# Adding and measuring the L1 sums by halves of 392 columns, and taking six turns of the row maxima one step later

**Profiler page.** How to read it: one execution, slowest core, us unless ns; L and a number is a source line. 1 busy time by engine, 2 the same in 40 slices (tenths; PEclk the granted TensorE clock), 3 DMA queues, 4 the chain that set the end, 5 groups by cost and what they waited for, 6 DMA issues and landing times.

```text
span 245.2 us, 4371 instructions; the slowest of 8 cores (243.5 to 245.2 us)
## 1 busy us (share of the span) xinstructions
PE 210.5 (86%) x1620; PEld 99.8 (41%) x1620; DVE 185.7 (76%) x488; ACT 153.4 (63%) x216; POOL 32.6 (13%) x39
## 2 busy tenths in 40 slices
PE   0299999999886797787899998997999999998942
PEld 0196445454675495364333333332333333321210
DVE  4556788848288588999997898979999889822635
ACT  2486813856562573642686776764886768888852
POOL 7000000000030922320000000003000300005530
PEclk9999999999999999999999999999999999999985
DMA  6930009973000037303031000340000200002101
GB/s 159 281 93 1 3 5 137 138 117 57 0 4 2 33 117 171 77 1 135 0 99 37 2 0 5 87 118 3 0 2 6 66 3 0 2 6 66 67 3 66
DMA packets 7169, 13.29 MB, mean 54 GB/s; under 512 B 2380, under 2 KB 5388, under 8 KB 7020
## 3 DMA queue, kind: packets, MB, share of 16 engines
q1 hardware_dynamic: 7148, 13.01, 22.8%
HBM read 7.67 MB, written 2.45 MB: 41 GB/s over the span
## 4 chain that ended last, share of the span: by engine, by line
PE 59%; DVE 24%; DMA 6%; issue 5%; ACT 4%; SPq 1%; DVEq 0%; ACTq 0%
PE ps L1155 24%; PE ps L1256 13%; PE ps L1051 7%; DVE arena L1709 5%; DVE arena L1705 5%; DMA par<-par_in 3%; PE ps L1098 2%; PE ps L1251 2%; PE ps L1149 2%; PE ps L1018 2%; DVE arena L1653 2%; DMA q_dram<-arena 2%; PE ps L1009 1%; DMA arena<-k_dram 1%; DVE arena L1829 1%
## 5 line engine op out<-in xcount | busy, mean ns | idle before, releaser
L937 ACT ACTIVATE arena<-ps,exp_scale 128x768 f32<-128x768 f32 (+1 forms) x96 | 83.8, 914 | 32.6 <-PE ps L1155 31.9
L1709 DVE TENSOR_REDUCE arena<-ps 128x1 f32<-128x392 f32 x164 | 83.5, 558 | 11.4 <-PE ps L1155 11.1
L1155 PE MATMUL ps<-arena 128*128 128x392 f16 (+2 forms) x384 | 79.2, 331 | 4.2 <-DVE arena L1705 1.9
L1155 PEld LDWEIGHTS ps<-arena 128*128 128x128 f16 x384 | 31.7, 98 | 62.1 <-DVE arena L1709 27.9
L1256 PE MATMUL ps<-arena 128*32 128x400 f32 (+1 forms) x384 | 41.4, 504 | 0.7 <-ACT arena L937 0.7
L818 ACT ACTIVATE arena<-ps,arena 128x784 int16<-128x784 f32 x16 | 14.5, 914 | 11.2 <-PE ps L1083 10.9
L1009 PE MATMUL ps<-par 128*128 128x128 f32 x114 | 17.5, 295 | 2.7 <-DVE tot L1417 1.8
L1083 PE MATMUL ps<-arena 96*128 96x392 f16 x96 | 17.4, 329 | 0.7 <-ACT arena L818 0.3
L1009 PEld LDWEIGHTS ps<-par 128*128 128x128 f32 x114 | 15.1, 201 | 6.0 <-DVE tot L1417 2.2
L676 POOL TENSOR_TENSOR arena<-arena 128x784 f32<-128x784 f32 x3 | 5.6, 1859 | 85.4 <-DMA arena<-den_dram 85.4
L1705 DVE TENSOR_REDUCE arena<-ps 128x2 f32<-128x784 f32 x18 | 16.3, 961 | 0.5 <-PE ps L1155 0.5
(11 more groups left out here) (183 smaller groups left out, 238.5 us busy)
## 6 DMA issues: line engine op xcount, KB each, us to landing
arena<-arena SPq DMA_DIRECT2D x32, 84.2 KB, 2.6
arena<-k_dram SPq DMA_DIRECT2D x6, 196.0 KB
arena<-q_dram SPq DMA_DIRECT2D x3, 392.0 KB
arena<-den_dram SPq DMA_DIRECT2D x12, 98.0 KB, 2.3
arena<-w_in SPq DMA_DIRECT2D x1, 1152.0 KB, 12.4
x<-x_in SPq DMA_DIRECT2D x2, 392.0 KB, 4.8
q_dram<-arena SPq DMA_DIRECT2D x4, 196.0 KB, 2.4
k_dram<-arena SPq DMA_DIRECT2D x4, 196.0 KB, 2.4
```

The lines of the kernel that those rows point to most:

```text
L937: nc.scalar.activation(probs[f % 2][:, 2 * pair:2 * pair + 2, 0:Q_COLS[c]], two(bank, Q_COLS[c]), ACT.Exp, scale=exp_scale[:, 0:1]).then_i ...
L1155: return nc.tensor.matmul(to[0:rows, :], stationary, moving, start=start, stop=stop)
L1709: v.tensor_reduce(mx[img % 2][:, c, unit:unit + 1], ps[:, max_bank(n + c), 0:CH], AX.X, ALU.max).then_inc(s_max_taken, 1)
```

**Starting point.**

| | before |
|---|---|
| median of three runs | 247.09 us |
| the profiled execution | 247.04 us |
| its span on the slowest core | 245.2 us (cores: 243.5 to 245.2) |
| TensorE matmul busy | 210.5 us (86%), 1620 instructions |
| VectorE busy | 185.7 us (76%), 488 instructions |
| ScalarE busy | 153.4 us (63%), 216 instructions |
| GpSimd busy | 32.6 us (13%) |
| chain that ended last | PE 59%, DVE 24%, DMA 6%, issue 5%, ACT 4% |

**Reference program.**

```python
x = x + L0(_gn(x))
x = x + L1(_gn(x))
x = x + L2(_gn(x))
x = x + L3(_gn(x))

# L1: four groups of 16 input channels, weights quantised to 2 bits
psum_p = vconv(xg_t, wq_p)          # positive weights
psum_n = vconv(xg_t, wq_n)          # negative weights
out_p = sum(lsq(psum_p, s_p, -128, 127), axis=0)   # round, clip, scale, add the groups
out_n = sum(lsq(psum_n, s_n, -128, 127), axis=0)
return out_p - out_n

# L2
y = einsum('bchw,vw->bchv', x, Wx)
out = einsum('bchv,kh->bckv', y, Wy)

# L3, with xs the normed tokens
attn = softmax(einsum('bihk,bjhk->bijh', q, k) * DK ** 0.5, axis=2)
h = einsum('bjhk,bijh->bihk', v, attn)
h = h @ w_out.T + b_out
h = h * sigmoid(h) + xs
```

**Patch.** The sums of each half now signal their own completion. The add takes one half at a time and is followed at once by that half's statistics; the second half's call also aggregates. In the first pair the two halves stand before the third and the fourth clipping of the second pair. The counts that others wait for are doubled. In L3 the turns of halves 1 to 6 come one step later; those of halves 0 and 7 stay.

```diff
         def turn_at(half):
-            return half_end(half) + 1
+            return half_end(half) + (1 if half == 0 else 2)
...
-        TURNS = {turn_at(half) + (half == 2 * B - 1): half for half in range(2 * B)}
+        TURNS = {turn_at(half): half for half in range(2 * B)}
...
-            pool.wait_ge(s_x_l1, NP)
+            pool.wait_ge(s_x_l1, 2 * NP)
...
-            act.wait_ge(s_x_l1, NP)
+            act.wait_ge(s_x_l1, 2 * NP)
...
-                if end == SUM_STEPS:
-                    last.then_inc(s_l1_summed, 1)
+                last.then_inc(s_l1_summed, 1)
...
                     if q == 0:
-                        pe.wait_ge(s_x_l1, 1)
+                        pe.wait_ge(s_x_l1, 2)
...
-                    pe.wait_ge(s_x_l1, NP)
+                    pe.wait_ge(s_x_l1, 2 * NP)
...
-                    if (p, u) == (1, 2):
-                        add_sums(0)
-                    if (p, u) == (1, 3):
-                        stats(0)
+                    if p == 1 and u in (2, 3):
+                        add_sums(0, u - 2)
...
-            def add_sums(p):
-                dve.wait_ge(s_l1_summed, p + 1)
-                v.scalar_tensor_tensor(halves(xp(p)), two(4 + 2 * p), sps_back[:, 0:1], halves(xp(p)),
+            def add_sums(p, c):
+                dve.wait_ge(s_l1_summed, 2 * p + c + 1)
+                half = xp(p)[:, c * CH:(c + 1) * CH]
+                v.scalar_tensor_tensor(half, ps[:, 4 + 2 * p + c, 0:CH], sps_back[:, 0:1], half,
                                        ALU.mult, ALU.add).then_inc(s_x_l1, 1)
-                dve.wait_ge(s_x_l1, p + 1)
+                dve.wait_ge(s_x_l1, 2 * p + c + 1)
+                last = v.bn_stats(bn4[:, p, c, :], half)
+                if c == 1:
+                    link(last)
+                    link(v.bn_aggr(mv[:, p, :], bn4[:, p, :, :].rearrange("p a b -> p (a b)")))
...
-            add_sums(1)
-            stats(1)
+            for c in range(2):
+                add_sums(1, c)
```

**Predicted.** The prediction took a chain alternating between VectorE and TensorE as the first bound, then, in the ring, TensorE with VectorE close behind. It summed 247.1 - 0.95 (front) - 1.2 (ring) = 244.9 us, range 243.7 to 246.4.

**Effect.** Change in run time: -1.0%.

The changed kernel takes 244.29 us (median of four runs, 244.12 to 245.18) against 247.15 us: a ratio of 0.9896, 95% interval 0.9881 to 0.991, so 2.86 us less by the medians and 2.6 us by the ratio. The forecast was 244.9 us, within 243.7 to 246.4.

The account below looks back on a forecast made before the run.

Parts of the forecast that it names:

- The ring brings 1.2 us of the 3.0 us that TensorE waited for the join: Ring of L3: with six turns one step later, TensorE works while VectorE joins; about 1.2 us of 3.0 gained.
- The later transfer of the maxima has six steps or more before it is needed: Ring of L3: moving the maxima's transfer later was taken to leave six steps or more before its use.
- No work is removed: Ring: the work stays and VectorE has only a few per cent of slack, so only about 1.2 us was taken.
- The first pair brings about 0.45 us: Front, first pair: normalised input about 1.0 us earlier; about 0.45 us of TensorE's 0.91 us wait arrives.
- the clipping as the bound: Front: second pair's sums need the last clipping, its rounding ending at 62.28 regardless; they start near 62.75 instead of 63.2.
- In the second pair the first of the two adds of L2 starts about 0.5 us earlier: Front, second pair: halves free VectorE near 69, L1149's first bank already full; first add about 0.5 us earlier.
- The later turns could starve VectorE: Ring rival: transpose behind two score matmuls, some 0.3 us at each of six turns; 248.0 us; slower given 0.06.
- The sum: Whole kernel: 247.1 us less 0.95 for the front and 1.2 for the ring gives 244.9 us.
- front term: Both pairs before the ring: the halves of sums and statistics keep 0.9 to 1.0 us, entered as 0.95.

**Why the forecast of the time held, and where its sum did not.**

The main cause of the measured gain is a collision in the ring of L3 that the later turns removed by accident, and that the forecast had not seen. That the time came out within 0.6 us of the 244.9 us forecast is in good part luck, as an unforeseen gain met an overrated one. Before, GpSimd's multiply of the first image's heads (1.85 us) fell on VectorE's join of the maxima on seven of eight cores, and one small instruction of the join, 12 columns wide, took 1.2 to 1.7 us in place of 0.17, with TensorE waiting behind it. With only a wait added that starts the multiply after the join, the kernel took 245.31 us against 247.46 (ratio 0.9928), and the second image of the ring 30.9 us in place of about 32.1. With only the turn of half 3 one step later, one turn of the six, it took 245.23 us: the transfer of that half's maxima stands ahead of the multiply's inputs in the queue. With the multiply pushed onto another join in the changed kernel, the ratio to the kernel before went from 0.9896 to 0.9958 (246.11 us against 247.14), and each core's ring from 120.8 us to 122.4.

Point by point:

- **The ring brings 1.2 us of the 3.0 us that TensorE waited for the join.** The mechanism that was given, TensorE filling another bank while VectorE joins, is real and worth 1.0 us: with the collision gone and no turn moved, the ring takes 121.8 us, with the turns as well 120.8. Each of the three images between the marks got 0.3 us shorter, and each held one turn of an odd half (1, 3, 5), before which TensorE had waited 0.52 us. Before the turns of the even halves 2, 4 and 6 it had not waited on the core without the collision; that they bring nothing was measured for half 4 alone. But the ring as a whole gave 2.2 us on the median core (123.0 to 120.8), since 1.2 us of collision went too. The failing step was to read the 3.0 us as five waits of one kind. They were 0.35 us (half 0, whose turn does not move), three of 0.52 and one of 1.09, and in front of the longest stood a 12-column copy of 1.74 us.
- **The later transfer of the maxima has six steps or more before it is needed.** True of the maxima, and it missed what stands behind that transfer in the queue: the inputs of GpSimd's multiply, which came later by it.
- **No work is removed.** True of the instructions, not of the time they took: VectorE's busy time fell from 185.7 to 184.4 us.
- **The first pair brings about 0.45 us.** The wait of 3.11 us for the sums fell to 0.61 and 0.23 us, as was said, and the aggregate was done over a microsecond sooner. The transform started only 0.26 us sooner, counted from the first sums. ScalarE works in the kernel's order, and its square root, placed behind the sixth rounding, came at 59.95 us after and 59.93 before, though after the change its input was ready at 59.19. With the root and what follows it one clipping earlier, the transform's first matmul moved 0.64 us forward and the next sums not at all, as they wait for the last clipping. So the term was mis-sized: 0.26 us. The forecast had the clipping as the bound, and it was not: it ended at 62.77 us, and the sums started at 62.92, once TensorE was through the transform's seven matmuls, 0.91 us after the first of them, as before. The clipping bounds them only when the root is moved too.
- **In the second pair the first of the two adds of L2 starts about 0.5 us earlier.** Wrong. VectorE was free, but waited 1.07 us for TensorE. The first add needs eight of the fourteen matmul records of the transform's last step (1.13 us in the chain that ended last), so its bank was full just as VectorE came free before. The forecast went by a row of the timeline that was cut off at 70 us and showed seven of the fourteen records (69.22 + 1.00), and put the bank full about half a microsecond too early (near 69.8 in place of 70.35). With the halves alone the path from the first sums to this add was 18.53 us in place of 18.79, and the kernel took 246.93 us (ratio 0.9983).
- **The later turns could starve VectorE.** They did not: after the turn's join VectorE has four maxima waiting (1.98 us without a gap) and the transpose comes meanwhile. VectorE waits for a turn in one place, 0.7 us, before the change and after it.
- **The sum.** Forecast: 0.95 + 1.2. Measured on the path: 0.26 from the halves, 1.0 from TensorE's waits, 1.2 from the collision on the median core and up to 1.6 on the slowest, about 2.5 to 2.8 in all, against 2.86 us by the medians and 2.6 by the ratio. The forecast held because a front term that was 0.7 us too large offset part of a gain that nobody had put in. The start of the ring also moves between the cores of one kernel (115.8 to 117.4 us within the profiled execution after), mostly by what comes before any changed instruction: the first sums start at 50.1 to 51.8 us there, and at 50.8 to 52.1 before. A few tenths of the difference can't be told from that.

**What to carry to other kernels.**

Before a total of waits is priced, look at its longest and at the durations of the instructions in front: one tiny instruction ten times its usual length on some cores, and not on others, was here a meeting with another engine, and cost more than the waits of the other turns together gave back (1.2 to 1.6 us against 1.0). A GpSimd instruction with slack can be held back by one wait until a critical group of VectorE is through (1.8 us of 247 here, by a single wait). And a value handed over earlier pays only up to the next instruction that stands in line by program order, here a square root behind a rounding, and then a clipping.

**What the runs showed of the hardware.**

A GpSimd `tensor_tensor` of 128x784 with all data in SBUF held up a VectorE `tensor_copy` or `tensor_scalar` from SBUF to SBUF for what was left of its 1.85 us, however small that was. The held instruction ended when the multiply did, within 0.03 us: `tensor_scalar` of 12 or 13 columns took 1.17 to 1.53 us before (cores 6 and 0) and 1.79 us in the run that forced the meeting, the copy 1.74 us (core 7). The multiply lost nothing. Not held were `tensor_reduce`, from SBUF (0.18 us within the multiply, core 0 before: 165.71 in 165.56 to 167.42) or from PSUM (1.03 us for two), and a copy from PSUM (0.27 us, core 0 after: 166.18 in 165.66 to 167.52). The page "SBUF — State Buffer" of the Trainium skill, section "SBUF: two separate sides", says that VectorE in its two-port modes and GpSimd share a port pair as an exclusive lock, which is held for a whole instruction while the other blocks. The traces agree in each of these cases, 1.74 us for 12 columns among them. The page "VectorE: DVE Perf Modes" of the Trainium skill, section "The perf-mode tier table", gives `tensor_reduce` only the plain mode and `tensor_copy` and `tensor_scalar` the faster ones, which agrees with which of these instructions were held.

An instruction with two SBUF inputs was held as well. Near the end of every kernel here VectorE multiplies 384 columns (L1830) beside GpSimd's third multiply. Core 7 before:

```profile
228.57 1.87 POOL L676 TENSOR_TENSOR arena<-arena 128x784 f32<-128x784 f32 x1
228.78 2.08 DVE L1830 TENSOR_TENSOR arena<-arena 128x384 f32<-128x384 f32 x1
...
242.03 0.43 DVE L1837 TENSOR_TENSOR x<-x,arena 128x264 f32<-128x264 f32 x1
```

It took 2.08 us, where one of 264 columns with nothing on GpSimd took 0.43 us and one of 392 columns half of 1.05 us. On all eight cores of all eight kernels it took 2.05 to 2.08 us and ended 0.41 or 0.42 us after the multiply, so it did its work once the multiply was over. The wait costs nothing that shows: TensorE had other work, and the matmuls that need the product (231.27) start without a gap. On core 3 before, a `scalar_tensor_tensor` of 12 columns with two SBUF inputs seems to have slipped through: it began 10 ns after the multiply (166.54 against 166.53) and took its 0.17 us. Starts on GpSimd are rough in the profile, so it may have been ahead.
